# Embedding rows first: position, class and bias rows are multiplied ahead of the patches in a vision-transformer kernel

## What was changed

`emb` is loaded as the first transfer of ScalarE's queue, ahead of the two halves of the weights. ScalarE's copy of the selector (`sel_r`) becomes its first operation, and VectorE prepares `emb_parts` ahead of the weights. TensorE issues the five products of the embedding rows right behind the warm-up; they now open the accumulation of each bank, and the last patch product of each tile closes it and releases VectorE. The warm-up has 7 products instead of 10.

```diff
-WARM_UP = 10
+WARM_UP = 7
...
         @block.scalar
         def _(act):
+            act.dma_start(emb_sb[:, :], emb).then_inc(emb_in, 16)
             for i in range(2):
                 cs = slice(i * PC // 2, (i + 1) * PC // 2)
                 act.dma_start(wT_sb[:, cs, :], wT[:, cs, :]).then_inc(wT_in[i], 16)
-            act.dma_start(emb_sb[:, :], emb).then_inc(emb_in, 16)
+            act.wait_ge(emb_in, 16)
+            act.activation(sel_r[:, :].rearrange("p (i s) -> p i s", i=IMAGES),
+                           emb_sb[:, D:D + SEQ].unsqueeze(1).to_broadcast([ALL_ROWS, IMAGES, SEQ]), ACT.Copy).then_inc(sel_ready, 1)
             act.wait_ge(zeros_ready, 1)
             act.activation(warm[:, :], zeros_bf[0:1, 0:1], ACT.Sqrt).then_inc(sqrt_table, 1)
...
-            act.wait_ge(emb_in, 16)
-            act.activation(sel_r[:, :].rearrange("p (i s) -> p i s", i=IMAGES),
-                           emb_sb[:, D:D + SEQ].unsqueeze(1).to_broadcast([ALL_ROWS, IMAGES, SEQ]), ACT.Copy).then_inc(sel_ready, 1)
...
             dve.memset(zeros_bf[:, :], 0.0).then_inc(zeros_ready, 1)
+            dve.wait_ge(emb_in, 16)
+            dve.tensor_copy(emb_parts[:, :], emb_sb[:, 0:D]).then_inc(emb_hi_ready, 1)
+            dve.wait_ge(emb_hi_ready, 1)
+            dve.tensor_tensor(emb_parts[LOW_ROWS:ALL_ROWS, :], emb_sb[LOW_ROWS:ALL_ROWS, 0:D],
+                              emb_parts[LOW_ROWS:ALL_ROWS, :].bitcast(f32), ALU.subtract).then_inc(emb_ready, 1)
             for i in range(2):
...
-            dve.wait_ge(emb_in, 16)
-            dve.tensor_copy(emb_parts[:, :], emb_sb[:, 0:D]).then_inc(emb_hi_ready, 1)
-            dve.wait_ge(emb_hi_ready, 1)
-            dve.tensor_tensor(emb_parts[LOW_ROWS:ALL_ROWS, :], emb_sb[LOW_ROWS:ALL_ROWS, 0:D],
-                              emb_parts[LOW_ROWS:ALL_ROWS, :].bitcast(f32), ALU.subtract).then_inc(emb_ready, 1)
...
                 for c in range(half * PC // 2, (half + 1) * PC // 2):
-                    mm(dst, patches_sb[:, t, c, 0:n], wT_sb[:, c, :], start=c == 0, stop=False)
+                    last = mm(dst, patches_sb[:, t, c, 0:n], wT_sb[:, c, :], start=False, stop=c == PC - 1)
+                if half == 1:
+                    last.then_inc(patch_mm, 1)
...
-                    mm(dst, hi[:, c, :], wT_hi[:, c, :], start=c == 0, stop=False)
+                    mm(dst, hi[:, c, :], wT_hi[:, c, :], start=False, stop=False)
...
-                    mm(dst, lo[:, c, :], wT_hi[:, c, :], start=False, stop=False)
+                    last = mm(dst, lo[:, c, :], wT_hi[:, c, :], start=False, stop=c == PC - 1)
+                last.then_inc(patch_mm, 1)
...
-                mm(dst, sel_r[:, s:s + n], emb_parts[:, :], start=False, stop=True).then_inc(patch_mm, 1)
+                mm(dst, sel_r[:, s:s + n], emb_parts[:, :], start=True, stop=False)
...
+            pe.wait_ge(sel_ready, 1)
+            pe.wait_ge(emb_ready, 1)
+            for t in range(NT):
+                add_rows(t)
             for half in range(2):
                 for t in range(SPLIT):
                     embed_half(t, half)
-            pe.wait_ge(sel_ready, 1)
-            pe.wait_ge(emb_ready, 1)
-            for t in range(SPLIT):
-                add_rows(t)
             pe.wait_ge(ident_in, 16)
             for t in range(SPLIT, NT):
                 embed(t)
-                add_rows(t)
                 transpose_ln(t - SPLIT)
```

## What the kernel has to compute

```python
patches = patchify(x)                          # 16 images x 36 patches x 768
proj = einsum('bnk,dk->bnd', patches, W) + b   # W: 256 x 768
out = concatenate([class_token, proj], axis=1) + pos_embedding   # 16 x 37 x 256
h = out
h = h + attention(LN(h))        # 16 heads, softmax over the 37 tokens of an image, Q, K, V and output weights
h = h + experts(LN(h))          # router, top 2 of 8 experts with a capacity, 256 -> 1024 -> 256
```

## Where the time went without the edit

| | |
|---|---|
| time, median of 3 | 182.3 us (182.11 to 182.59) |
| the profiled execution | 182.38 us |
| its span in the profile | 180.5 us |
| TensorE matmul busy | 173.5 us, 96% |
| VectorE busy | 119.6 us, 66% |
| ScalarE busy | 109.9 us, 61% |
| GpSimd busy | 86.4 us, 48% |
| chain that ended last, TensorE's share | 82% |

### One profiled run, no edit

One profiled execution on the slowest core, in us unless ns is written; L12 is line 12 of the kernel. 1 busy time (PEld: TensorE's weight loads), 2 busy tenths in 40 slices (PEclk: granted clock), 3 DMA queues, 4 the chain that ended last, 5 costly groups with the idle time before them and its releaser, 6 DMA issues.

```text
span 180.5 us, 4155 instructions
## 1 busy us (share of the span) xinstructions
PE 173.5 (96%) x1525; PEld 158.1 (88%) x1525; DVE 119.6 (66%) x282; ACT 109.9 (61%) x379; POOL 86.4 (48%) x81
## 2 busy tenths in 40 slices
PE   7999999999999999999999999999999999999990
PEld 2799887899988888888899999979899999999980
DVE  0855684791267777789947779889757556656540
ACT  3165795356587756668958342765947666765720
POOL 1048869796032444445461034305506577198833
PEclk9999999999999999999999999999999999999999
DMA  5999946757600000029410049999019899412122
GB/s 166 377 408 409 373 125 186 180 131 255 212 4 0 0 4 0 5 22 353 150 84 36 0 95 359 306 390 357 30 25 371 239 355 366 113 22 25 22 22 22
DMA packets 17601, 29.78 MB, mean 165 GB/s; under 512 B 1730, under 2 KB 13186, under 8 KB 17489
## 3 DMA queue, kind: packets, MB, share of 16 engines
q1 hardware_dynamic: 16270, 27.82, 46.1%
q0 software_dynamic: 896, 0.79, 3.6%
q10 hardware_dynamic: 416, 0.92, 1.5%
HBM read 25.70 MB, written 1.39 MB: 150 GB/s over the span
## 4 chain that ended last, share of the span: by engine, by line
PE 82%; ACT 6%; DVE 5%; issue 2%; DMA 2%; POOLq 1%; POOL 1%; DVEq 0%; ACTq 0%
PE bank L1341 15%; PE bank L1084 12%; PE bank L1358 11%; PE bank L1185 8%; PE bank L1056 8%; ACT e_sb L535 6%; PE bank L1224 4%; PE bank L1165 4%; PE bank L1148 3%; PE bank L1000 3%; PE bank L1091 2%; PE bank L1136 2%; DMA out<-y_sb,row_at 2%; PE bank L1037 1%; DVE neg_max L732 1%
## 5 line engine op out<-in xcount | busy, mean ns | idle before, releaser
L535 ACT ACTIVATE e_sb<-bank,neg_max 111x111 f32<-111x111 f32 (+1 forms) x96 | 31.7, 360 | 12.5 <-DVE neg_max L732 12.5
L388 POOL TENSOR_TENSOR e_sb<-e_sb,row_inv 111x444 f32<-111x444 f32 (+1 forms) x24 | 20.1, 844 | 34.9 <-DVE row_inv L751 34.9
L1341 PE MATMUL bank<-xe_sb,w 128*128 128x93 f32 x256 | 29.8, 275 | 0.1
L1341 PEld LDWEIGHTS bank<-xe_sb,w 128*128 128x128 f32 x256 | 29.2, 192 | 0.5 <-issue 0.4
L420 POOL TENSOR_TENSOR w_lo<-w,w_hi 128x1024 fp32r<-128x1024 f32 x8 | 21.6, 2702 | 9.5 <-DVE gate_parts L924 5.9
L430 POOL DMA_INDIRECT out<-y_sb,row_at x8 | 12.9, 1610 | 19.5 <-DVE y_sb L985 10.9
L598 ACT ACTIVATE w_hi<-w 128x1024 fp32r<-128x1024 f32 x16 | 16.1, 1052 | 9.9 <-PE bank L1358 9.9
L535 ACT ACTIVATION_READ_ACCUMULATOR e_sb<-bank,neg_max 111x1 f32 (+1 forms) x96 | 21.4, 223 | 0.0
L1084 PE MATMUL bank<-lnT_hi,w_hi 128*128 128x296 f32 x64 | 20.7, 324 | 0.2 <-DVE kT_sb L765 0.2
L640 ACT ACTIVATE bank<-bank,b_sb 128x93 f32<-128x93 f32 x64 | 15.9, 315 | 7.3 <-PE bank L1341 7.3
L1084 PE MATMUL bank<-lnT_hi,wqk_lo 128*128 128x296 f32 x64 | 19.1, 299 | 0.0
(11 more groups left out here) (153 smaller groups left out, 435.8 us busy)
## 6 DMA issues: line engine op xcount, KB each, us to landing
w<-w SPq DMA_DIRECT2D x16, 1024.0 KB, 7.4
patches_sb<-patches SPq DMA_DIRECT2D x3, 384.0 KB, 6.4
w_raw<-wv SPq DMA_DIRECT2D x1, 1024.0 KB, 9.2
w_raw<-wq SPq DMA_DIRECT2D x1, 1024.0 KB, 12.0
w_raw<-wk SPq DMA_DIRECT2D x1, 1024.0 KB, 15.1
wo_sb<-wo SPq DMA_DIRECT2D x1, 1024.0 KB, 17.4
wT_sb<-wT ACTq DMA_DIRECT2D x2, 384.0 KB, 4.9
patches_sb<-patches SPq DMA_DIRECT2D x4, 192.0 KB, 5.4
```

Of the source, the lines that this page charges most:

```text
L388: pool.tensor_tensor(e, e, row_inv[0:n, g % 2, b, :].unsqueeze(2).to_broadcast([n, 4, n]), ALU.mult).then_inc(norm_ready, 1)
L535: act.activation(e_sb[0:n, g % 2, b, j, 0:n], score_bank(g, b)[0:n, j * W3:j * W3 + n], ACT.Exp, bias=neg_max[0:n, g % 2, b, j:j + 1], acc ...
L1341: last = mm(bank[UP_BANKS[i]][:, k * CAP:(k + 1) * CAP], w1_sb[e][:, c, hc * 128:(hc + 1) * 128], xe_sb[:, c, e, :], start=c == 0, stop=c ...
```

## On the chip

The kernel now needs 0.69% more time.

The changed kernel takes 183.68 us (183.24 to 184.19, 5 executions) against 182.3 us before (182.11 to 182.81); the ratio is 1.0069, with a 95% interval of 1.0044 to 1.0095. The profiled execution took 183.24 us, its span is 181.4 us (before: 182.38 and 180.5).

The account below looks back on a forecast made before the run. TensorE was taken as the bound, loads close behind. Most of the 0.60 us of embedding products leaving the path stays, perhaps 0.1 us is taken back: about 0.5 us less, 181.8 us, within 181.2 and 182.7 us.

Parts of the forecast that it names:

- The table, issued first on its queue: Start of kernel: table there by about 3.3 us, its preparations on ScalarE and VectorE ended near 4.0 us.
- The five embedding products: Behind the warm-up: about 1.2 us at the slower pace, ending near 5.5 us; patch products start about where they did.
- the forecast of 0.5 us less: Whole kernel: the sum of the predicted effects, about 0.5 us less, with 181.8 us the likeliest time.
- The 0.60 us of embedding products: Behind the patch products: the five products leave the path there, 0.60 us in all, and most of it stays.
- The first two low parts of the value weights: Ahead of the value projection: done at 18.45 us, the near next wait, taking perhaps 0.1 us back.
- The weights were to be ready about 0.4 us later: Ahead of patch products: weights issued one place later (0.45 us), first patch product loads at about 5.4 instead of 5.06 us.
- The forecast of a slower outcome: Kernel start: selector copy waits for a 1.28 us table load, TensorE idles; costs 1 to 1.5 us, 182.9 us; chance 0.15.

## Looking back

### Why the prediction was wrong

The change moves the five products that add position, class and bias rows (the embedding products) ahead of the patch products, loads their table first, and cuts the warm-up (products of zeros on TensorE) from ten products to seven. I had forecast 181.8 us, within 181.2 and 182.7 us; the measured 183.68 us, 1.4 us above the 182.3 us of before, lies outside.

**The main cause.** Three warm-up products were dropped, and TensorE idled between their end at 4.36 us and the embedding products at 5.06 us while its clock was still at 1.2 GHz. The clock then rose to 2.4 GHz late, at 8.59 us in the profiled execution against 6.41 us in the kernel before, and until then everything TensorE did took the slower pace. Changing nothing but the number of warm-up products shows it. With the embedding products first, 5 warm-up products (idle for 1.43 us) put six of six executions at 183.19 us or above; 7 put five of five in the first measurement, and six of twelve in a second, at 183.24 us or above; 9 and 10 (idle for 0.09 us and not at all) put none of 24 above 182.70 us. The kernel before with nothing changed but 7 warm-up products instead of 10 had five of twelve at 183.39 us or above. Loading and preparing the table first, with the old order of products and 10 warm-up products, had none of twelve above 182.89 us. In the runs that cut the warm-up, fewer products and a longer idle stretch always came together; that the clock answers to the idling, and not to the smaller number of products, is not shown.

**Why only some executions.** With 7 warm-up products the times fall into two groups with nothing between them, in the changed kernel 181.43 to 181.76 us and 183.24 us or more. The moment of the rise differs by itself. Up to 3.97 us TensorE had done the same in four kernels with 9 or 10 warm-up products, and the clock rose at 3.97, 4.77, 6.41 and 7.19 us in their profiled executions. The Trainium skill, TensorE: Matmul & The Clock Gate, in its Part 1 on the clock gate, says that the window in which the gate watches TensorE is "free-running — it doesn't reset when your kernel starts". The differing moments agree with that. With 7 warm-up products two more traces show an early rise: at 3.90 us in the changed kernel (181.70 us) and at 4.26 us in the old order (182.08 us), both ahead of the gap, and both of these executions are in the lower of their kernel's two groups. The other profiled execution of the changed kernel (183.24 us, in the upper group) had its rise behind the gap. For the executions that were not profiled, that those above 183 us are the ones with the late rise is inferred from their times.

**Step by step.**

- The table, issued first on its queue, was to be there by about 3.3 us, and its preparations were to end near 4.0 us, ahead of the warm-up's end near 4.3 us. This step failed. The transfer took 3.40 us from its issue at 0.73 us and landed at 4.14 us, and the preparation was done at 4.92 us. The warm-up ended near 4.3 us as forecast, at 4.36 us, so it ended first, 0.70 us ahead of the first embedding product. That is the gap.
- The five embedding products were to take about 1.2 us at the slower pace and to end near 5.5 us, so that patch products start about where they did. They took 1.40 us and began late: patch products started 0.83 us later, at 6.46 us.
- That the 24 patch records would keep their 5.63 us was not said but assumed in the sum. They took 6.29 us. With this step and the two before it the forecast of 0.5 us less became 0.9 us more in the traced pair.
- The 0.60 us of embedding products were to leave the path behind the warm-up, and most of it was to stay. This held where the clock was up early: the value projection starts at 18.16 and 18.19 us in the new order (9 and 7 warm-up products) and at 18.54 and 18.66 us in the old one (7 warm-up products; 10 with the loads of the change), 0.35 to 0.50 us earlier. With 9 warm-up products the new order measures a ratio of 0.9982 (0.9963 to 1.0000), 0.3 us less at the middle of an interval that just touches no change.
- The first two low parts of the value weights, done at 18.45 us before, were to be the next wait and to take perhaps 0.1 us back. They took nothing back: with 9 warm-up products they were done at 17.39 us, and TensorE waited for none of them.
- The weights were to be ready about 0.4 us later, without harm. VectorE could start on them at 5.49 us instead of 4.98 us, and the patch products of the changed kernel did not wait for them. With the loads of the change alone the ratio is 1.0006 (0.9988 to 1.0024); there TensorE did wait 0.67 us for the weights in the traced execution, so a cost of up to 0.4 us is not excluded in that kernel.
- The forecast of a slower outcome had the right effect and the wrong cause. It named 182.9 us, by TensorE idling and running the first patch products at the pace of the warm-up, because the selector's copy would wait for a table load of 1.28 us. That load ran from 2.14 to 3.42 us in both kernels, ahead of the table's arrival; ScalarE waited 0.74 us for the transfer. The second table load, which the change does add at 4.88 us, held nobody up. I gave 0.15 to this outcome, while only 0.3 us lay between my estimate for the preparations (4.0 us) and that for the end of the warm-up (4.3 us).

**How large the loss is** depends on how many executions of the changed kernel fall in the upper group (above 183.2 us; the lower one lies below 181.8 us): the first measurement of the changed kernel (five of five) gave a ratio of 1.0069, the second (six of twelve, on another chip) 1.0037. Over the two, eleven of seventeen were in it.

### What to carry to other kernels

A warm-up has to last until the real work's data are there, not until they are expected. Here 9 warm-up products that ended 0.09 us before the first product of real data cost nothing, and 7 that ended 0.70 us before it put six of twelve executions 2.0 us above the other six, by the medians. When a change shortens a warm-up, take the arrival of what comes next from the trace with a margin, and look at the times of single executions: here two groups with nothing between them came from the clock, and a median of five could have hidden or exaggerated them.

### What the runs showed of the hardware that I had not expected

- The rise of the clock differed by more than 3 us between executions with unbroken warm-ups in which TensorE had done the same up to the earlier rise: 3.97 us and 7.19 us. That this makes much of the spread of the kernel before (181.44 to 182.78 us) is likely but not shown, as one execution of it was profiled.
- Idling on the two sides of the rise had different effects. Once the clock was up, 0.67, 0.97 and 1.04 us without work left it up; ahead of the rise, 0.70 us and 1.43 us of idling went with rises at 8.59 and 10.03 us. Which gaps between 0.09 and 0.70 us would do harm was not tried.
- A transfer of 128.2 KB (the table) that was first on its queue took 3.3 to 3.5 us from its issue to its landing, beside the patches on the other queue; the forecast had allowed it 2.6 us.
